# Three stored steps in each Sinkhorn round and ten beside the choice of the 64 largest; another place for w2's loads; late rows turned between output products

**Profile.** One profiled execution on the slowest core, in us unless ns is written; L12 is line 12 of the kernel. 1 busy time (PEld: TensorE's weight loads), 2 busy tenths in 40 slices (PEclk: granted clock), 3 DMA queues, 4 the chain that ended last, 5 costly groups with the idle time before them and its releaser, 6 DMA issues.

```text
span 1175.5 us, 23928 instructions
## 1 busy us (share of the span) xinstructions
PE 1098.7 (93%) x9200; PEld 954.3 (81%) x9200; DVE 530.9 (45%) x1046; ACT 710.5 (60%) x1301; POOL 664.5 (57%) x670
## 2 busy tenths in 40 slices
PE   8999999999878684998899999999999999999996
PEld 7777777777656573898899999999999999999996
DVE  5555656587624452445533334333433343333332
ACT  4565565666424462686766666666666666666663
POOL 3134444433353555667757776676667766776644
PEclk9999999999889887999999999999999999999998
DMA  3122222221242312445434444344434443444333
GB/s 89 39 70 86 72 87 83 66 61 52 90 142 72 99 55 81 95 85 107 100 77 94 97 96 97 81 98 100 93 87 96 96 98 85 91 104 95 78 36 37
DMA packets 110320, 98.92 MB, mean 84 GB/s; under 512 B 12800, under 2 KB 104064, under 8 KB 110208
## 3 DMA queue, kind: packets, MB, share of 16 engines
q1 hardware_dynamic: 85632, 63.82, 18.3%
q0 software_dynamic: 24576, 33.57, 17.5%
HBM read 71.92 MB, written 25.43 MB: 83 GB/s over the span
## 4 chain that ended last, share of the span: by engine, by line
PE 55%; issue 3%; POOL 1%; DVE 1%; ACT 1%; POOLq 0%; ACTq 0%
PE ex_hidden_ps L1706 25%; PE out_ps L1714 14%; PE first_bank L1714 13%; PE ex_xT_ps L1692 2%; DVE h_lo L1670 1%; POOL out_x L1581 1%; POOL w_lo L1563 0%; ACT h_hi L1632 0%; POOLq L1503 0%; ACT o_rows L1613 0%; ACT w_hi L1602 0%; ACT hidden L1627 0%; DVE ex_x_lo L1650 0%; ACT hidden L1624 0%; ACT ex_x_hi L1606 0%
## 5 line engine op out<-in xcount | busy, mean ns | idle before, releaser
L1670 DVE TENSOR_TENSOR h_lo<-hidden,h_hi 128x512 fp32r<-128x512 f32 x248 | 203.1, 820 | 431.6 <-ACT h_hi L1632 431.5
L1624 ACT ACTIVATE hidden<-ex_hidden_ps,consts 128x512 f32<-128x512 f32 x224 | 154.2, 688 | 183.6 <-PE ex_hidden_ps L1706 181.6
L1563 POOL TENSOR_TENSOR w_lo<-w_in,w_hi 128x512 fp32r<-128x512 f32 x120 | 171.5, 1445 | 161.4 <-ACT w_hi L1602 161.0
L1581 POOL DMA_INDIRECT out_x<-o_rows,slot_row x128 | 206.6, 1614 | 52.3 <-issue 33.4
L1706 PE MATMUL ex_hidden_ps<-ex_x_hi,w_hi 128*128 128x512 f32 x448 | 182.9, 408 | 1.4 <-DVE ex_x_lo L1650 1.4
L1706 PE MATMUL ex_hidden_ps<-ex_x_lo,w_hi 128*128 128x512 f32 x448 | 178.9, 399 | 0.0
L1706 PE MATMUL ex_hidden_ps<-ex_x_hi,w_lo 128*128 128x512 f32 x448 | 176.7, 394 | 0.0
L1632 ACT ACTIVATE h_hi<-hidden 128x512 fp32r<-128x512 f32 x248 | 156.9, 633 | 23.4 <-ACT hidden L1624 1.1
L1714 PE MATMUL out_ps<-w_hi,h_hi 128*128 128x256 f32 x512 | 145.0, 283 | 3.8 <-DVE h_lo L1670 3.8
L1714 PE MATMUL out_ps<-w_hi,h_lo 128*128 128x256 f32 x512 | 145.3, 284 | 0.0
L1714 PE MATMUL out_ps<-w_lo,h_hi 128*128 128x256 f32 x512 | 145.2, 284 | 0.0
(11 more groups left out here) (207 smaller groups left out, 2291.3 us busy)
## 6 DMA issues: line engine op xcount, KB each, us to landing
w_in<-in_w SPq DMA_DIRECT2D x272, 128.0 KB, 2.3
recip_rows<-slot_index_scratch SPq DMA_DIRECT2D x64, 128.0 KB, 2.7
x_in<-in_x SPq DMA_DIRECT2D x16, 256.0 KB, 2.8
x_scratch<-x SPq DMA_DIRECT2D x32, 128.0 KB, 1.7
out_x<-x_out SPq DMA_DIRECT2D x16, 256.0 KB, 2.2
x_rows<-x_scratch,slot_row POOLq DMA_INDIRECT x128, 2.8
recip_rows<-in_w SPq DMA_DIRECT2D x16, 128.0 KB, 2.4
b<-in_b SPq DMA_DIRECT2D x16, 128.0 KB, 3.2
```

Of the source, the lines that this page charges most:

```text
L1563: pool.tensor_tensor(w_lo[e % 2][:, m, :], w_in[m % W_RING][:, :], w_hi[e % 2][:, m, :].bitcast(F32), ALU.subtract).then_inc(w_done, 1)
L1581: pool.indirect_dma_start(out=dram["out"], out_offset=bass.IndirectOffsetOnAxis(ap=slot_row[:, e, TS * h + t:TS * h + t + 1], axis=0), in_ ...
L1624: act.activation(hidden[q % 2][:, :], hidden_ps[f % 2][:, :], ACT.Gelu_apprx_tanh, bias=consts[:, e, m:m + 1]).then_inc(gelu_done, 1)
L1670: dve.tensor_tensor(h_lo[q % 4][:, :], hidden[q % 2][:, :], h_hi[q % 4][:, :].bitcast(F32), ALU.subtract).then_inc(h_done, 1)
```

**Old kernel.**

| | us |
|---|---|
| median of three runs | 1181.42 |
| lowest, highest | 1178.88, 1183.46 |
| the profiled execution | 1177.35 |
| its span in the trace | 1175.5 |
| TensorE busy in the span | 1098.7 (93%) |
| VectorE, ScalarE, GpSimd busy | 530.9, 710.5, 664.5 |

**Reference program.**

```python
t = logits / tau
for _ in range(n_iters):                       # 6
    t = t - logsumexp(t, axis=-2, keepdims=True)
    t = t - logsumexp(t, axis=-1, keepdims=True)
affinity = exp(t)
gates, idx = top_k(affinity, CAP)              # 64 of 256
expert_in = take_along_axis(x[:, None], idx[..., None], axis=2)
h = gelu(einsum('becd,edf->becf', expert_in, w1) + b1)
expert_out = einsum('becf,efd->becd', h, w2) + b2
out = zeros_like(x).at[..., idx].add(gates[..., None] * expert_out)
```

**Change tried.** The table and the generator `window_steps` are written anew: four stored steps stand ahead of the first Sinkhorn round instead of five, three in each round instead of four, and so ten instead of three behind the last. The last ten are all copied by ScalarE (`late`). The fetch for expert 1 stands later, the division of batch 15 earlier, and GpSimd divides batch 14 ahead of the first fetch. w1's splits run six steps ahead instead of five, and the turns stand one step later. `w0` is split once in each half round from round 2 on, its first two loads are issued at round 0, and the load of m + 2 stands at the split of m.

VectorE's choice, the gelu table and the listing stand at `affinity`, ahead of the ten steps. The first four tiles of expert 0 are activated between these; the other four, the eight output products, the transposes of the slots, the fetch and the turns of the first late visit's rows are steps of a list behind them. For four of the tiles the low part is VectorE's. `fetch_late` fetches one visit only, and the second block starts without turns and with a fetch of the second visit's rows on GpSimd.

```diff
...
-                ("turn", 0, 0), ("x2", 1, 14), ("logits", 0, 14), ("x2T", 1, 14), ("fetch", 1, 0), ("turn", 0, 1),
...
-                ("turn", 1, 0))
-    at, split, w0 = 5, M + 2, 0
+                ("turn", 0, 0), ("x2", 1, 14), ("logits", 0, 14), ("x2T", 1, 14), ("turn", 0, 1), ("normed", 0, 15),
+                ("logits", 1, 14), ("raw", 0, 0), ("fc", 0, 15), ("fc", 1, 15), ("x2", 0, 15), ("raw", 0, 1),
+                ("x2T", 0, 15), ("x2", 1, 15), ("fetch", 1, 0), ("raw", 0, 2), ("logits", 0, 15), ("x2T", 1, 15),
...
+                ("w1", 1, 0), ("raw", 0, 3), ("logits", 1, 15), ("w1", 1, 1))
+    at = 4
     def raw_step(at):
-        if at + 5 < M * RAW:
-            yield "w1", (at + 5) // M, (at + 5) % M
-        if at % M in (3, 5) and at // M + 1 < RAW:
-            yield "turn", at // M + 1, at % M // 4
-            if at % M == 5 and at // M + 2 < RAW:
+        if M <= at + 6 < M * RAW:
+            yield "w1", (at + 6) // M, (at + 6) % M
+        if at % M in (4, 6) and at // M + 1 < RAW:
+            yield "turn", at // M + 1, at % M // 5
+            if at % M == 6 and at // M + 2 < RAW:
                 yield "fetch", at // M + 2, 0
         yield "raw", at // M, at % M
 
@@ -88,19 +87,29 @@
         yield "sum", n, 0
         yield from raw_step(at + 1)
         yield "to_n", n, 0
+        if n >= 2:
+            yield "w0", 0, 2 * n - 4
         yield from raw_step(at + 2)
         yield "norm", n, 0
-        yield from raw_step(at + 3)
+        if n >= 2:
+            yield "w0", 0, 2 * n - 3
         if n < SINKHORN - 1:
             yield "to_e", n, 0
-        at += 4
-        if n >= 2:
-            yield "w0", 0, 2 * n - 4
-            yield "w0", 0, 2 * n - 3
+        at += 3
     yield "affinity", 0, 0
+    first = at
     while at < M * RAW:
         yield from raw_step(at)
         at += 1
+        if (at - first) % 2 == 0 and (at - first) // 2 <= 4:
+            yield "activate", 0, (at - first) // 2 - 1
+    yield from (("slots", 1, 0), ("out", 0, 0), ("out", 0, 1), ("activate", 0, 4), ("out", 0, 2), ("activate", 0, 5),
+                ("out", 0, 3), ("activate", 0, 6), ("out", 0, 4), ("turn", RAW, 0), ("activate", 0, 7), ("out", 0, 5),
+                ("turn", RAW, 1), ("out", 0, 6), ("out", 0, 7))
+
+
+def late(e, m):
+    return M * e + m >= 4 + 3 * SINKHORN
...
-            at = 4 * (i - SINKHORN_AT) + c - 1 - 2 * SINKHORN
-            return (2 * at, 2 * at + 1) if 0 <= at < 4 else ()
+            return {(B - 2, 1): (0,), (B - 2, 2): (1,), (B - 2, 3): (2,), (B - 1, 0): (3, 4), (B - 1, 1): (5, 6, 7)}.get((i, c), ())
...
-                elif step == "w0":
-                    load_w0(b)
+                elif step == "shift" and part == 0:
+                    load_w0(0)
+                    load_w0(1)
+                elif step == "w0" and b + 2 < M:
+                    load_w0(b + 2)
...
-            def fetch_late(n):
-                e, h = VISITS[n]
+                pool.tensor_tensor(h_lo[m % 4], hidden[m % 2], h_hi[m % 4].bitcast(F32), ALU.subtract).then_inc(h_done_pool, 1)
+
+            def fetch_late():
                 pool.wait_ge(rows_turned, KD * RAW)
                 pool.wait_ge(slots_kept[1], 1)
-                if n == 0:
-                    for t in range(T):
-                        pool.wait_ge(x2_stored[t], 16 * B)
+                for t in range(T):
+                    pool.wait_ge(x2_stored[t], 16 * B)
                 for t in range(T * 2):
                     pool.indirect_dma_start(
-                        out=x_rows[n % 2][t][:, :], out_offset=None, in_=keep["x2_rows"],
-                        in_offset=bass.IndirectOffsetOnAxis(ap=slot_row[:, e, 4 * h + t:4 * h + t + 1], axis=0)
-                    ).then_inc(keep["rows_in"][n % 2], 16)
+                        out=x_rows[0][t][:, :], out_offset=None, in_=keep["x2_rows"],
+                        in_offset=bass.IndirectOffsetOnAxis(ap=slot_row[:, 0, 4 + t:4 + t + 1], axis=0)
+                    ).then_inc(keep["rows_in"][0], 16)
 
             def fetch_rows(e):
...
+            normalise(B - 2)
             pool.wait_ge(slots_kept[0], 1)
             fetch_rows(0)
-            normalise(B - 2)
...
-            for m in range(M):
-                split_hidden(m)
-            for n in range(2):
-                fetch_late(n)
+                elif step == "activate" and b < 4:
+                    split_hidden(b)
+                elif step == "slots":
+                    fetch_late()
...
                 if m == 0:
-                    act.wait_ge(raw_done, M * RAW)
-                    act.wait_ge(raw_kept[1], M * RAW // 2)
+                    act.wait_ge(raw_done, M * (RAW - 1))
+                    act.wait_ge(raw_kept[1], M // 2)
                 else:
                     if m >= 2:
-                        act.wait_ge(h_done, m - 1)
+                        act.wait_ge(*first_h(m - 2))
...
-                act.activation(stash[e][:, m, :], hidden_ps[m % 2][:, :], ACT.Copy).then_inc(raw_kept[0], 1)
+                act.activation(stash[e][:, m, :], hidden_ps[m % 2][:, :], ACT.Copy).then_inc(raw_kept[m % 2], 1)
...
-                elif step == "raw" and b % 2 == 0:
+                elif step == "raw" and (b % 2 == 0 or late(part, b)):
                     keep_raw(part, b)
+                elif step == "activate":
+                    activate(b)
...
-            act.preload_act_table_set("gelu_apprx_tanh_and_others")
-            for m in range(M):
-                activate(m)
+                    act.preload_act_table_set("gelu_apprx_tanh_and_others")
...
                 if k == 0:
-                    pe.wait_ge(rows_in[e % 2], 64 * (e // 2 + 1))
+                    if e == RAW:
+                        pe.wait_ge(keep["rows_in"][0], 64)
+                    else:
+                        pe.wait_ge(rows_in[e % 2], 64 * (e // 2 + 1))
...
+                elif step == "slots":
+                    pe.wait_ge(recip_done, B)
+                    pe.wait_ge(slots_kept[0], 1)
+                    turn_slots(1)
+                elif step == "out":
+                    first_out(b)
...
-            for m in range(M):
-                first_out(m)
-            pe.wait_ge(recip_done, B)
-            pe.wait_ge(slots_kept[0], 1)
-            turn_slots(1)
...
+            def split_hidden(m):
+                dve.wait_ge(h_hi_done, m + 1)
+                dve.tensor_tensor(h_lo[m % 4], hidden[m % 2], h_hi[m % 4].bitcast(F32), ALU.subtract).then_inc(h_done_dve, 1)
...
-                elif step == "raw" and b % 2 == 1:
+                elif step == "raw" and b % 2 == 1 and not late(part, b):
                     keep_raw(part, b)
+                elif step == "affinity":
+                    for r in range(CAP // 8):
+                        top_round(1, r)
+                    list_slots(1)
+                elif step == "slots":
+                    keep_slots(1)
+                elif step == "activate" and b >= 4:
+                    split_hidden(b)
...
-            for r in range(CAP // 8):
-                top_round(1, r)
-            list_slots(1)
-            keep_slots(1)
...
-                pool.wait_ge(x_turned, KD * (n - 2) + KD)
+                if n >= 3:
+                    pool.wait_ge(x_turned, KD * (n - 3) + KD)
...
+            fetch_rows(1)
...
-            for k in range(KD):
-                round_x(0, k)
...
-            for k in range(KD):
-                split_x_lo(0, k)
...
-                if n > 0:
-                    pe.wait_ge(x_done, KD * (n - 1) + k + 1)
+                if n >= 2:
+                    pe.wait_ge(x_done, KD * (n - 2) + k + 1)
...
-                if m == 0:
-                    pe.wait_ge(x_done, KD * n + KD)
+                if m == 0 and n > 0:
+                    pe.wait_ge(x_done, KD * n)
...
-            for k in range(KD):
-                turn_rows(0, k)
...
```

17 lines of the change are left out of this document (8 added, 9 removed).

**Forecast.** A chain of small steps over all engines bounds 325 to 463 us, TensorE alone after it. The second visit's turn comes 12.0 us earlier, less 2.3 for a slow spell: 9.6; 1177.35 - 9.6 = 1167.75, plus 4.07: 1171.8, range 1163 to 1179.

**After the run.** The kernel now needs 0.74% less time.

| | median us | runs | ratio to the kernel before, 95% interval |
|---|---|---|---|
| kernel before | 1177.79 | 7 | |
| changed kernel | 1170.82 (1164.88 to 1173.43) | 7 | 0.9926 [0.9905, 0.9946] |

By the ratio, which is clear of 1, the change makes the kernel 8.7 us faster (6.4 to 11.2); the two medians lie 7.0 apart. Four more runs of the kernel before stand beside the changed one here, so its median is 1177.79, not the 1181.42 known ahead. The profiled execution of the changed kernel took 1169.49 us with a span of 1167.7, 7.8 less than before.

A forecast was written before the change was run, and what follows sets the result against it.

The forecast's parts named there:

- Step 6: Into the second block: switch taken as 2.0 us, to 444.5; second visit's turn at 451.3, before 463.41; gain 9.6 us.
- rival B: Gain half eaten: block switch costs 3.05 us, four slow-clock spells 3.2 each instead of 2.3; gain 4.95, 1176.5 us; 22%.
- Step 1: GpSimd's multiplications for batch 14 ahead of the first row fetch: gain 3.85 us, first stored step from 346.15 to 342.3.
- Step 2: Ahead of the rounds: new wait of 3.0 us at the turn of expert 1's rows; round 0's first transposes at 363.5.
- Step 3: Sinkhorn rounds with three stored steps: 17.2 + 20.0 us, plus 1.9 for late w2 loads; last norm ends at 402.6.
- Step 4: At the choice: two of ten stored steps run beside it, TensorE stands 11 us, eight steps follow, until 428.85.
- Rival A: All ten stored steps run beside the choice with no stand: gain 22.9 us, 1158.5; 5%.
- Steps 5 and 6: First block's end: slots, outputs, late rows with a 0.75 us stand, until 442.5; then the switch and the second visit's turn.
- rival C: Switch is short (0.35 us) and the clock holds over the stands of 3 and 2.5 us: gain 15.9, 1165.5; 15%.
- the prediction's own sign: Expert part: less than 98% busy after 480 us would show it not shifted whole, and the prediction wrong.

The follow-up runs named there:

- turn early: Changed kernel with the second turn of expert 3's rows moved ahead of the affinity and the choice: 1157.42 us, ratio 0.9814 to the kernel before.
- both fetches: Changed kernel with the second visit's four row fetches moved back into the first block, behind the first visit's: 1167.00 us, ratio 0.9903 to the kernel before.
- held back: Changed kernel with the second visit's fetches in the first block, held until TensorE has done seven of eight output products: 1169.99 us, ratio 0.9940.
- behind four splits: Changed kernel with both visits' fetches in the first block and the third visit's fetches behind GpSimd's first four splits in the second: 1161.47 us, ratio 0.9864.
- w2's loads old: Changed kernel with each load of w2's rows issued at its own split step again: 1181.67 us, ratio 1.0046 to the kernel before.

**Why the prediction was right.**

The forecast of 1171.8 stands against 1170.82 measured, the sign and most of the mechanism with it. That it came within 1 us is luck: its sum, 9.6 us in the trace, came out as 7.8, and the median of the kernel before was 3.6 us lower than the one the forecast was fixed to; fixed to the later one it would have said 1168.2, 2.6 too low. (Step 6's last subtraction also gives 9.8 by its own numbers, 463.41 - 451.3 - 2.3, not 9.6.) By steps:

| point | forecast | measured | lost or won since the point before |
|---|---|---|---|
| first stored step | 342.3 | 342.93 | 0.6 late |
| first transposes of round 0 | 363.5 | 366.00 | 1.9 late |
| end of the last norm | 402.6 | 405.52 | 0.4 late |
| transposes of the slots | 428.85 | 432.13 | 0.4 late |
| end of the last output product | 442.5 | 446.6 | 0.8 late |
| first product of the second block | 444.5 | 446.96 | 1.6 early |
| turn of the second visit's rows | 451.3 | 454.04 | 0.3 late |

These differences are small against what executions differ by. Five of the experiments have the changed kernel's program up to the first stored step, so six traces show the same instructions there, with the same stand of 3.27 us, ended between 316.43 and 319.33:

| | changed | turn early | both fetches | held back | behind four splits | w2's loads old |
|---|---|---|---|---|---|---|
| granted clock, 318 to 330 us | 0.72 | 0.50 | 0.72 | 0.86 | 0.77 | 0.50 |
| first stored step | 342.93 | 344.56 | 343.28 | 340.77 | 341.28 | 344.54 |

So one stand is followed by slow spells of different length, which is what rival B's second half supposed, and a row of the table above that is off by less than some 2 us says nothing against its step.

**Step 1** held: the stand of 2.76 us and the slow projection went. What was left out is the first half's list, moved by the same diff to a later quarter. It made the stand of 3.27 us at 318.93, with slow matmuls until 325. The prediction never priced it, though TensorE's transposes wait for this list. The experiment with batch 14's multiplication alone gave 4.78 us at the first stored step, against 3.2 in the changed kernel; the difference of 1.6 would be the list's price, but by the six traces it can also be chance.

**Step 2** named the new wait, its place and its size: 3.0 us forecast, 3.20 measured, released by the fetch. Of the 1.9 us 0.9 is in the stored step and the two projections of batch 15, the first of which ran at 1.2 GHz (3.56 us for eight matmuls, 1.97 at the fast clock), where the step had let fewer be slow; 0.5 lies between them and the fetch, 0.4 behind it. The fetch started at 353.30, not near 351.2.

**Step 3** held: 39.5 us from the first transposes to the last norm, for 39.1. Of the 1.9 us for the w2 loads 1.6 came, in two waits. How much hangs on these loads, 14 us, only the experiment showed.

**Step 4** held in every part: TensorE stood 10.88 us (11 forecast), released by ex_x_lo, and the eight steps behind it took 13.7 (13.4). Rival A, no stand, did not come, and the experiment that makes it true gave 13.2 us, for which the prediction had 13.3.

**Steps 5 and 6.** The stand of 0.75 us was 0.59. The switch took 0.33, where 2.0 had been taken between the bounds. The lower bound, 3.1 less the 2.7 of landing, met it by luck: the landing counts from the fetch's start and the 3.1 us from its end 0.95 later, so in the kernel before 1.3 us lay behind the landing, not 0.35. The stand at the second turn was 4.07 us, at the upper edge of the stated 2 to 4, and the slow clock behind it cost 1.6 us (4.85 us from the turn to the end of the output products, for 0.44 + 1.39 + 1.42). There the changed kernel is 7.6 us ahead of the kernel before.

The slow spells behind the stands of 3.20, 10.88 and 4.07 us cost 2.8, 2.6 and 1.6 us, and behind the 0.59 there was none. So the 2.3 taken for a spell was fair, and rival B's 3.2 each did not come, nor its long switch; of rival C came the switch, not the clock.

**The expert part** was shifted whole. But its three stands behind h_lo (2.8, 3.8, 3.8 us), the same in both kernels, were in no row that the prediction shows. They end at 489.78, 543.60 and 584.15 in the kernel before; the 98.5% of the earlier trace rows begins at 600. The stretch ahead of it, before and after:

```profile
460.00:600.00 140.00, 129.52 (x857) 119.76 (x856) 65.48 (x77) 99.95 (x171) 92.24 (x67) 0.95 0.45 95
...
460.00:600.00 140.00, 129.54 (x873) 120.42 (x872) 66.34 (x77) 100.12 (x172) 91.55 (x67) 0.96 0.44 95
```

For the same reason the prediction's own sign, less than 98% busy after 480 us, could not have told anything: the kernel before has 97.2% there itself.

**What to carry to other kernels.**

Move a step only after listing, for each engine, what now stands behind it: three of the four stands of this change were a short operation queued behind a long one (a subtraction of 0.7 us behind a choice of 11.5, a fetch behind two deviations that come 10 us later, a list behind three more rounds). Moving the first past its neighbour gave 13.2 us, the second 4.6; for the list the stand went, but no gain is clear of noise. Price each by its own stand, then measure the sum, since small gains may overlap. Read busy time up to the stretch that is called finished: 98.5% from 600 us on said nothing of the 140 us before, where TensorE stood three times, up to 3.8 us. The way its helpers' work was grouped there and behind was worth 13.8 us, the whole change 8.7.

**What the runs showed of the hardware.**

The second block opened 1.3 us after GpSimd's last row fetch had landed (five traces in the table above, landings of 2.7 to 3.6 us), and 0.33 us after TensorE's last product where the landing was long over. A two-input subtraction on VectorE of 0.69 us took 4.68 beside three GpSimd subtractions in a row and 1.50 beside a single one, and ended 0.55 and 0.56 us after them. In the changed kernel the stands of 3.27, 3.20, 10.88 and 4.07 us were each followed by some microseconds of matmuls at 1.2 GHz; behind the switch of 0.33 us the clock stayed at 2.4 GHz. It also fell without a long stand: the first stored step (342.93) ran slow behind five waits of 0.32 to 1.21 us within 10 us. How long it stays low is not fixed by the stand: six traces with the same stand of 3.27 us had granted clocks from 0.50 to 0.86 over the same stretch.
